# Second attention of a fused two-layer kernel: scores of even and odd head pairs in two PSUM bank pairs, maxima and three last-layer tiles in the pair just left, one identity product per slot

**Profile.** The page is one execution under the profiler, slowest core; times in us unless marked ns, Lnnn a source line. Parts: engine busy times, 40 slices in busy tenths (PEclk is TensorE's granted clock), DMA queues, the critical chain, the costliest instruction groups (busy, mean ns, idle before and its releaser), DMA issues.

```text
span 411.3 us, 5215 instructions
## 1 busy us (share of the span) xinstructions
PE 269.0 (65%) x1862; PEld 154.1 (37%) x1867; DVE 296.2 (72%) x536; ACT 208.0 (51%) x422; POOL 39.0 (9%) x61
## 2 busy tenths in 40 slices
PE   0142846537538566837766777979897997966654
PEld 0121413314315224415321344536554663634543
DVE  3998999799797995775398869694567336065861
ACT  5716695775884965271342227434475453232621
POOL 3110120120120114001001201010000000000000
PEclk9999999958956968895685689698699698595996
DMA  6200225236335252005022523474000000000011
GB/s 221 73 0 1 53 51 102 53 69 165 75 57 97 51 104 52 1 1 96 8 51 51 104 51 70 85 202 105 0 2 2 2 0 2 1 0 0 27 38 40
DMA packets 8089, 22.22 MB, mean 54 GB/s; under 512 B 1536, under 2 KB 2944, under 8 KB 7680
## 3 DMA queue, kind: packets, MB, share of 16 engines
q0 software_dynamic: 4032, 14.68, 19.0%
q1 hardware_dynamic: 4032, 7.21, 5.1%
HBM read 6.16 MB, written 1.05 MB: 18 GB/s over the span
## 4 chain that ended last, share of the span: by engine, by line
DVE 38%; PE 34%; issue 12%; ACT 10%; DMA 4%; POOL 0%; DVEq 0%; ACTq 0%; POOLq 0%
DVE fwd L656 6%; PE PS L1222 4%; PE PM L1105 4%; PE PS L1112 3%; PE PM L1053 3%; DVE kp L885 3%; PE PO L1238 3%; DVE bwd L662 2%; PE PM L1166 2%; DMA fwd<-mid 2%; DMA fwd<-bwd 2%; PE PM L1175 2%; ACT E L498 2%; DVE rsum L759 2%; DVE G L631 2%
## 5 line engine op out<-in xcount | busy, mean ns | idle before, releaser
L885 DVE TENSOR_REDUCE kp<-PS 128x2 f32<-128x256 f32 x64 | 32.3, 550 | 17.8 <-PE PS L1199 17.6
L576 ACT ACTIVATE E<-PS 128x384 f32<-128x384 f32 x64 | 27.8, 488 | 30.0 <-PE PS L1222 30.0
L1112 PE MATMUL PS<-identb 128*128 128x512 bf16 x86 | 31.4, 453 | 16.2 <-ACT E L576 8.7
L498 ACT ACTIVATE E<-PS,negc,escale 128x256 f32<-128x256 f32 x64 | 35.2, 569 | 6.9 <-PE PS L1067 6.9
L1080 PE MATMUL PO<-E,vt 128*32 128x256 f32 x256 | 25.6, 536 | 12.2 <-DVE ytok L787 9.4
L1053 PE MATMUL PM<-ident,kp 128*128 128x128 f32 x128 | 24.4, 353 | 13.1 <-DVE kp L702 7.6
L1088 PE MATMUL PO<-ident,yc 128*128 128x128 f32 x64 | 16.9, 355 | 20.8 <-ACT yc L473 20.7
L490 ACT ACTIVATE E<-PS,negc,escale 128x1024 f32<-128x1024 f32 x16 | 19.2, 1200 | 21.1 <-PE PS L1067 21.1
L1067 PE MATMUL PS<-TP 32*128 32x256 f16 x256 | 20.2, 335 | 9.6 <-DVE TP L714 6.1
L1041 PE MATMUL PM<-w,sg 128*128 128x256 f32 x32 | 12.6, 560 | 21.2 <-DVE sg L689 21.2
L1053 PEld LDWEIGHTS PM<-ident,kp 128*128 128x128 f32 x128 | 19.4, 182 | 18.4 <-issue 9.3
(11 more groups left out here) (179 smaller groups left out, 611.8 us busy)
## 6 DMA issues: line engine op xcount, KB each, us to landing
fwd<-mid POOLq DMA_DIRECT2D x14, 512.0 KB, 4.5
fwd<-bwd POOLq DMA_DIRECT2D x14, 512.0 KB, 4.5
kT<-in_kT SPq DMA_DIRECT2D x4, 256.0 KB, 4.7
xT<-in_xT SPq DMA_DIRECT2D x4, 256.0 KB, 6.5
G<-in_attn SPq DMA_DIRECT2D x1, 1024.0 KB, 4.9
ek<-in_w SPq DMA_DIRECT2D x1, 1024.0 KB, 5.2
ekv<-in_w SPq DMA_DIRECT2D x1, 1024.0 KB, 9.6
out<-mid SPq DMA_DIRECT2D x8, 128.0 KB, 1.7
```

Source lines behind the costliest of these rows:

```text
L498: nc.scalar.activation(E[:, p % 4, i, v * T:(v + 1) * T], PS[:, 2 + i, v * T:(v + 1) * T], ACT.Exp, bias=negc[:], scale=escale[:], accum_o ...
L576: nc.scalar.activation(E[:, p % 4, i, 0:384], PS[:, i, 0:384], ACT.Exp, scale=QSCALE).then_inc(S["e1_done"], 1)
L885: nc.vector.tensor_reduce(kp[:, b % 2, u * H + 2 * j:u * H + 2 * j + 2, D], PS[:, at0:at0 + 2, lo:hi], AX, ALU.max, negate=True).then_inc( ...
L1112: nc.tensor.matmul(bank, identb[:], identb[:, None, :].broadcast_to([P, 4, P]), start=True, stop=True)
```

**Starting point.**

- device time, median: 412.3 us
- the profiled execution: 413.1 us, span 411.3 us
- granted TensorE clock, mean over the span: 0.829 of full
- PE busy: 269.0 us (65%), 1862 instructions
- DVE busy: 296.2 us (72%)
- ACT busy: 208.0 us (51%)
- chain that ended last: DVE 38%, PE 34%, issue 12%, ACT 10%, DMA 4%

**Reference program.**

```python
q, k, v = (x @ w.T).reshape(B, T, 16, 16).transpose(0, 2, 1, 3)  for w_q, w_k, w_v
q, k = rope(q), rope(k)
scores = einsum("bhqd,bhkd->bhqk", q, k) / 4
scores = where(block_mask, scores, -inf)       # causal by blocks of 64
attn = softmax(scores, axis=-1)
ctx = einsum("bhqk,bhkd->bhqd", attn, v) ...;  return ctx @ w_o.T
...
h = bitlinear(x, w1);  h = square(relu(h));  return bitlinear(h, w2)   # last layer
```

**Patch.** The scores of pair p go to banks 0 and 1 for even p, 2 and 3 for odd p. The maxima of pair p + 11 are placed in slot p ahead of its scores, in the bank pair of the pair before, behind a wait for both exponentials of that pair. A new function, `pair_free`, stands at the head of the slot: it waits until VectorE has reduced the maxima of the slot before (or, where none are left, until the exponentials of the pair before last are done, and until `relu` has left a tile of the slot before) and issues one identity product. Three hidden tiles (slots 24, 26 and 30) move ahead of their slot's scores, behind the wait for the previous pair's exponentials; the fourth (slot 32) waits for the last pair's exponentials. `LEAD` becomes 12, with p - 1 + LEAD in the place of p + LEAD, so that maxima stay in the same slots.

```diff
-        LEAD = 11
-        def max_bank(n):
-            return 2 if n >= LEAD or (LEAD - n) % 2 == 0 else 0
+        LEAD = 12
+        def pair_bank(p):
+            return 2 * (p % 2)
...
# ScalarE
-                        nc.scalar.activation(E[:, p % 4, i, 0:384], PS[:, i, 0:384], ACT.Exp,
+                        nc.scalar.activation(E[:, p % 4, i, 0:384], PS[:, pair_bank(p) + i, 0:384], ACT.Exp,
...
# VectorE
-                if 0 <= p + LEAD < B * PAIRS:
-                    negmax(p + LEAD)
+                if 0 <= p - 1 + LEAD < B * PAIRS:
+                    negmax(p - 1 + LEAD)
...
# TensorE, maxima(n)
-                    pe.wait_ge(S["negmax_done"], 2 * (n if n > LEAD else n - 1))
-                at0 = max_bank(n)
+                    pe.wait_ge(S["negmax_done"], 2 * (n - 1))
+                at0 = pair_bank(n - LEAD)
                 if n < LEAD:
                     heat(PS[:, at0, :], 2)
+                else:
+                    pe.wait_ge(S["e1_done"], 2 * (n - LEAD + 1))
...
# TensorE, scores1(p)
-                if p == 0:
-                    pe.wait_ge(S["y8_done"], B)
-                if p == 0:
-                    pe.wait_ge(S["negmax_done"], 2 * LEAD)
+                at0 = pair_bank(p)
                 for v in range(TT):
                     for i in range(2):
-                        if v == 0 and p >= 1:
-                            pe.wait_ge(S["e1_done"], 2 * (p - 1) + i + 1)
-                        if v == 0 and i == 0:
-                            heat(PS[:, i, :], 2)
...
+            def pair_free(p):
+                if p - 2 + LEAD < B * PAIRS:
+                    pe.wait_ge(S["negmax_done"], 2 * (p - 1 + LEAD))
+                else:
+                    pe.wait_ge(S["e1_done"], 2 * (p - 1))
+                for t in due(HIDDEN[:4], p - 1):
+                    pe.wait_ge(S["relu_done"], t + 1)
+                heat(PS[:, pair_bank(p), :], 1)
...
# TensorE, hidden(t)
-                if t == 0:
-                    pe.wait_ge(S["negmax_done"], 2 * B * PAIRS)
-                elif t < 4:
-                    pe.wait_ge(S["relu_done"], t)
+                if t < 4:
+                    pe.wait_ge(S["e1_done"], 2 * HIDDEN[t])
...
# TensorE, the slot
                 if 0 <= p < B * PAIRS:
+                    pair_free(p)
+                if 0 <= p - 1 + LEAD < B * PAIRS:
+                    maxima(p - 1 + LEAD)
+                for t in due(HIDDEN[:4], p):
+                    hidden(t)
+                if 0 <= p < B * PAIRS:
                     scores1(p)
-                if 0 <= p + LEAD < B * PAIRS:
-                    maxima(p + LEAD)
...
                 for t in due(HIDDEN, p):
-                    hidden(t)
+                    if t >= 4:
+                        hidden(t)
```

More of the change, by code:

```diff
@@ L1209, in scores1 @@
                     pe.wait_ge(S["qT1_done"], b + 1)
-                if p == 0:
-                    pe.wait_ge(S["y8_done"], B)
-                if p == 0:
-                    pe.wait_ge(S["negmax_done"], 2 * LEAD)
                 q, k = qT1[b % 2], kT1[b % 3]
+                at0 = pair_bank(p)
                 for v in range(TT):
                     for i in range(2):
-                        if v == 0 and p >= 1:
-                            pe.wait_ge(S["e1_done"], 2 * (p - 1) + i + 1)
-                        if v == 0 and i == 0:
-                            heat(PS[:, i, :], 2)
                         r = SLOT * (2 * (j % 2) + i)
-                        ins = nc.tensor.matmul(PS[:, i, 2 * v * P:2 * P + v * P], k[r:r + ROWS, c, v * P:(v + 1) * P],
+                        ins = nc.tensor.matmul(PS[:, at0 + i, 2 * v * P:2 * P + v * P], k[r:r + ROWS, c, v * P:(v + 1) * P],
                                                q[r:r + ROWS, c, v * P:2 * P], start=True, stop=True)
```

**Estimate beforehand.** No engine was taken as always full: TensorE carries most work, but scores wait for the previous pair's exponentials and sometimes VectorE's maxima. Terms -6.8 - 2.5 + 4.5 + 1.5 = -3.3 us gave 409 us, range 402 to 416.

**After the run.** Slower: a run takes 3.0% more time than it did.

The changed kernel takes 426.28 us (median of 11 runs, 425.59 to 428.24), the kernel before 415.16 us beside it (10 runs, 411.33 to 419.56): 1.0303 times as long, 95% interval 1.0271 to 1.0335. Slower by 3%, where a gain of 3 us was forecast. Some executions of a kernel run in a slower state; the ratios and their intervals compare the others, so a ratio need not be that of the medians beside it. The profiled execution took 425.65 us with a span of 423.5 us, against 413.1 and 411.3 us; the granted clock over the span is 0.803 against 0.829.

A forecast was written before the change was run, and what follows sets the result against it.

The forecast's parts named there:

- the price of the waits: Second attention: TensorE's 5 waits for late VectorE maxima (7.2 us) would each cost 0.9 us more, 4.5 us lost.
- strongest way to slower: The scores' new VectorE waits leave TensorE idle and cold in twice as many slots; 417 us, chance of slower 0.09.
- moving three tiles ahead of the scores: Last-layer tiles delay exponentials; their 1.22 us evacuation starts earlier, but next scores wait for it: 1.5 us lost.
- The loop of a slot without other work: Exponentials, maxima, scores and small gaps again take about 2.1 to 2.25 us, so even slots up to 20 win nothing.
- The saving on identity products: Odd slots, bound by TensorE, win one product each: 16 times 0.43 us, 6.8 us gained.
- scores that run a pair ahead from slot 21 on: With no maxima left, 0.5 us is won in each of five even slots, 2.5 us.

**Why the prediction was wrong.**

The prediction was 409 us, a gain of 3.3 us; the ratio measured is 1.0303 (1.0271 to 1.0335).

**The main cause.** The change puts waits for VectorE ahead of the scores, at the head of TensorE's slot: for the maxima of the slot before, and in the late slots for the evacuation of a hidden tile. TensorE goes through its work in order, so it stands idle, up to 4.6 us at a time, and behind such waits its matmuls run at the lower clock level. With only the wait for the maxima added, the kernel before took 1.0323 times as long (1.0294 to 1.0353); with only three tiles and their waits moved, 1.0137 times (1.01 to 1.0173). From the first pair's exponentials to the last pair's, the changed kernel takes 13.2 us more: TensorE is idle for 10.5 us more, the work other than identity products takes 9.5 us more at a granted clock of 0.74 in the place of 0.84, and the identity products take 6.8 us less.

The clearest fall is in slot 20: ahead of a wait of 3.66 us for the maxima the value products took 0.86 us, the next ones behind it 1.51 us. The Trainium skill, "TensorE: Matmul & The Clock Gate", section "HAM oscillation — how this bites in real kernels", describes the same for waits on DMA: where TensorE waits between short pieces of work, the clock gate goes back to half rate and the next piece starts cold. The trace agrees, by the 0.86 and 1.51 us. In the late slots the clock fell behind a wait of only 1.47 us and was still low when the wait of 4.58 us began.

**What the clock alone is worth.** Ten identity products put ahead of each of five such waits brought the changed kernel from 1.0303 to 1.0056 times the kernel before. The other work fell to 87.0 us, from 98.2 us (88.7 in the kernel before), while idle time and identity products together took 42.3 us, in the place of 41.1. So the clock is worth about as much as the whole loss. It does not follow that the loss is the clock alone. With only the slot of the 4.58 us wait filled, the stretch from pair 24 to pair 27, 11.6 us before and 17.8 us after the change, still took 16.9 us; the gain came behind it, from pair 27 to pair 31, 12.6 us in the place of 17.8, where the kernel before was mostly at half clock too (0.62) and took 18.2 us. The same products in the kernel before, without the new waits, were not tried; they might make that kernel faster as well.

**The step that failed: the price of the waits.** The prediction took the number of waits from the kernel before (5 for the maxima) and gave each 0.9 us, for a product and the scores that now stand behind it, 4.5 us in all. The changed kernel is 6.7 us later by pair 23, counted from pair 0 and before any tile, where the prediction had a small gain. With the scores' wait for the maxima added to the kernel before, and nothing else, the time was 1.0323 times (1.0294 to 1.0353), some 13 us: three times the term. The count was low, since the scores now meet waits that used to end unseen behind them (8 for the maxima and 3 for the tiles, 23.5 us, in the place of 5 with 7.2 us). And a wait was priced by what it puts off, at the durations of the full clock; what follows it at half clock was left out. The half clock also works back on the waits: in slot 8 the projections that VectorE needs took 6.63 us, against 3.70 us, and the maxima that the scores wait for came later for it. The prediction's strongest way to slower named idle and cold TensorE, with 417 us, but its sum did not carry it.

**The tiles were mis-sized.** 1.5 us of loss was forecast for moving three tiles ahead of the scores. Alone in the kernel before the move made it 1.0137 times as long (1.01 to 1.0173), some 6 us; with the late slots of the changed kernel, tiles and scores, put back as before, it was as fast as the kernel before (0.9996, 0.9955 to 1.0037). The forecast saw that the next scores would wait for the evacuation. It took the evacuation to start earlier; in slot 27 it started 5.0 us behind the start of the exponentials of pair 26, against 4.1 us before. It did not see that the quantisation, 3.2 us of small VectorE steps, stands ahead of that evacuation in slot 27, and that the kernel before used just this time for the scores and the value products.

**What was right.** The loop of a slot without other work was forecast at 2.1 to 2.25 us and took 2.05 us. The saving on identity products has the forecast size, but by luck. It was forecast as 16 products of 0.43 us, 6.8 us; one product was saved in each of 32 slots, but at full clock one takes 0.39 us where two took 0.61 us, so some 0.2 us each. With the second one put back the changed kernel went from 1.0303 to 1.045 times, some 6 us. The gain was there, and idle time and clock (20.0 us) lost it threefold. The 2.5 us forecast for scores that run a pair ahead from slot 21 on did not show: pairs 22 and 23 lie 1.94 us apart, against 2.09, and from pair 24 on the tiles' waits stand there.

**What falls as an explanation.** That one product less per slot cooled TensorE: with both back the clock over the attention was 0.76, with one 0.74, and the time was longer. The product in each slot stands behind the wait, when the idle time is over; the ones that helped stood ahead of it, ten in a row. Which of the two matters more, the side or the number, was not separated.

**What stays open.** Why the waits up to slot 21 cost some 13 us in the old order, but leave the pairs of the changed kernel only 6 to 7 us late, and nothing in the end when the late part is as before. Added up, the wait for the maxima (1.0323) and the tiles (1.0137), each alone in the kernel before, give the 1.045 of the changed kernel with both products, but not the 0.9996 without the late part. Nor is it shown what the ten products would do in the kernel before. Nor did the kernel before with one product in each slot settle what it is worth there: its runs lay between 404.52 and 420.41 us.

**What to carry to other kernels.**

When a buffer change moves a wait ahead of work in an in-order queue, list what used to run while that wait was pending, and look up when the engine waited for will really be done there, not how long it was waited for before. Price TensorE's waits twice: the idle time, and the work behind it at the lower clock, and look up whether that work was at the lower clock already. Where a wait can't be moved back, matmuls into a free bank ahead of it may be worth trying: here they cost little and raised the clock, while one more product behind each wait only added to the time. When such a filling brings the time back, look up where: it may have mended something else.

**What the runs showed of the hardware that was not expected.**

Forty identity products more, ten ahead of each of four waits, made the kernel with the added wait faster by 2.7 parts in a hundred (1.0323 to 1.0051). The granted clock over five pairs behind one of them rose from 0.72 to 1.00, and these took 18.7 us in the place of 24.0, which the kernel without the wait needs too (at 0.79). Thirty-two more, one behind each wait, made the changed kernel slower by 1.5 parts in a hundred (1.0303 to 1.045), with the clock at 0.76 against 0.74.

TensorE was busy nearly all the time in one stretch, and yet for most of it at the lower level: from pair 28 to pair 31 the kernel before shows it busy for 15.26 of 15.40 us at a granted clock of 0.61. The scores there took 1.65 us up to 355.85 us, and 0.92 us again from 360.67 us on. In the changed kernel ten identity products in slot 27, begun at half clock, were followed by 12.6 us at 0.99.
